# Five of eight one-hot buffers built on ScalarE instead of VectorE

**Profile.** How to read it: one execution, slowest core, us unless ns; L and a number is a source line. 1 busy time by engine, 2 the same in 40 slices (tenths; PEclk the granted TensorE clock), 3 DMA queues, 4 the chain that set the end, 5 groups by cost and what they waited for, 6 DMA issues and landing times.

```text
span 1330.2 us, 23488 instructions; the slowest of 8 cores (1313.8 to 1330.2 us)
## 1 busy us (share of the span) xinstructions
PE 1120.5 (84%) x8198; PEld 932.1 (70%) x8198; DVE 1134.1 (85%) x3578; ACT 353.8 (27%) x871; POOL 914.2 (69%) x1164
## 2 busy tenths in 40 slices
PE   3478799988988799978998898979998899888587
PEld 2356677867777687867786777768786777776575
DVE  2898999998999989999999999998999897775025
ACT  1314222150415131341315031513124131500003
POOL 0036779777878778787878787877868788787100
PEclk9756988987899879998899899997998789969767
DMA  9200101010101001010101010100101010100340
GB/s 305 81 31 18 33 2 51 14 38 19 42 23 35 23 13 51 2 48 10 42 23 39 19 43 23 31 27 13 41 9 38 19 39 15 39 11 7 122 151 32
DMA packets 81430, 53.96 MB, mean 41 GB/s; under 512 B 53408, under 2 KB 78112, under 8 KB 80288
## 3 DMA queue, kind: packets, MB, share of 16 engines
q1 hardware_dynamic: 81312, 52.47, 13.7%
HBM read 41.97 MB, written 10.49 MB: 39 GB/s over the span
## 4 chain that ended last, share of the span: by engine, by line
DVE 40%; PE 32%; POOL 11%; issue 10%; ACT 5%; DMA 1%; SPq 1%; DVEq 0%; POOLq 0%; ACTq 0%
PE ps_f L1580 8%; PE ps_a L1580 8%; PE ps_h L1580 7%; PE ps_u L1580 7%; DVE ring L1557 5%; DVE t_kk L1540 4%; DVE ps_u L1546 4%; POOL zr L716 3%; POOL t_dvk L741 3%; POOL t_dvk L747 2%; PE ps_s L1580 2%; POOL zr L712 2%; DVE scores L1205 2%; DVE topi L1162 1%; DVE gh L1300 1%
## 5 line engine op out<-in xcount | busy, mean ns | idle before, releaser
L741 POOL TENSOR_TENSOR t_dvk<-ring,decay 128x384 f32<-128x384 f32 x256 | 230.4, 900 | 196.7 <-DVE ring L1557 196.6
L1580 PE MATMUL ps_u<-t_kk,cst 128*128 128x384 f32 x512 | 251.2, 576 | 103.3 <-DVE t_kk L1540 101.8
L1580 PEld LDWEIGHTS ps_f<-zr,cst 128*128 128x128 f32 x2048 | 264.3, 207 | 18.9 <-issue 4.2
L1580 PE MATMUL ps_f<-zr,cst 128*128 128x96 f32 x2048 | 267.6, 290 | 0.0
L716 POOL TENSOR_TENSOR zr<-ring,r_t 128x256 f32<-128x256 f32 x256 | 215.3, 856 | 0.0
L1546 DVE TENSOR_TENSOR ps_u<-ps_u,behind 128x384 f32<-128x384 f32 x256 | 141.8, 554 | 75.8 <-PE ps_u L1580 75.6
L1580 PEld LDWEIGHTS ps_u<-t_kk,cst 128*128 128x128 f32 x512 | 86.9, 208 | 135.8 <-DVE t_kk L1540 130.8
L747 POOL TENSOR_TENSOR t_dvk<-t_dvk,vk 128x128 f32<-128x128 f32 x256 | 160.2, 626 | 24.8 <-POOL t_dvk L741 0.9
L1580 PEld LDWEIGHTS ps_h<-xh,wdown 128*128 128x128 f32 x1024 | 133.4, 208 | 37.4 <-ACT gh L946 32.4
L1580 PE MATMUL ps_h<-xh,wdown 128*128 128x128 f32 x1024 | 139.7, 294 | 21.0 <-ACT gh L946 20.9
L1540 DVE TENSOR_TENSOR t_kk<-ring,ps_k 128x384 f32<-128x384 f32 x256 | 139.6, 545 | 3.8
(11 more groups left out here) (274 smaller groups left out, 1706.2 us busy)
## 6 DMA issues: line engine op xcount, KB each, us to landing
vk<-v_scratch SPq DMA_DIRECT2D x128, 128.0 KB
x_in<-in_x SPq DMA_DIRECT2D x16, 256.0 KB, 2.8
wdown<-in_down SPq DMA_DIRECT2D x1, 4096.0 KB, 25.0
wup<-in_up SPq DMA_DIRECT2D x1, 4096.0 KB, 36.5
zr<-kept SPq DMA_DIRECT2D x3, 1024.0 KB, 7.7
cst<-in_params SPq DMA_DIRECT2D x1, 2651.5 KB, 10.7
kept_v<-xxx SPq DMA_DIRECT2D x16, 128.0 KB, 1.9
kept<-yr SPq DMA_DIRECT2D x32, 64.0 KB, 2.0
```

What stands on the lines that cost most here:

```text
L741: gp.tensor_tensor(v(t_dvk, 0, *STATE), state_after(j - 1), of_step(decay[turn.par], j), ALU.mult).then_inc(s_pd, 1)
L1580: return te.matmul(o, lhs, rhs, start=first, stop=last)
```

**Starting point.**

| What | Value |
|---|---|
| Time, median of 3 runs | 1331.59 us (1329.18 to 1361.63) |
| The profiled execution, its own time | 1331.95 us |
| Its span, slowest core (core 4) | 1330.2 us |
| Spans of the cores, granted clock | 1313.8 to 1330.2 us, 0.876 to 0.890 |
| VectorE (DVE) busy | 1134.1 us, 85% |
| TensorE matmul (PE) busy | 1120.5 us, 84% |
| GpSimd (POOL) busy | 914.2 us, 69% |
| ScalarE (ACT) busy | 353.8 us, 27% |
| Chain that ended last | DVE 40%, PE 32%, POOL 11%, issue 10%, ACT 5% |

**Computes.**

```python
def step(S, inp):                                   # once per token
    r_, w_, k_, v_, kk_, b_ = inp
    sab = einsum('bhvk,bhk->bhv', S, kk_)
    S = S * exp(w_) + sab[..., None] * b_ + v_[..., None] * k_
    y = einsum('bhvk,bhk->bhv', S, r_)
...
vals, best = top_k(all_scores, 10)
expert_idx = take_along_axis(all_indices, best)
scores = softmax(vals)
h = einsum('bsd,bshkd->bshk', x, W_down[expert_idx])
h = gelu(h) * scores
out = einsum('bshk,bshkd->bsd', h, W_up[expert_idx])
...
x = x + recurrent(xn) * silu(experts(xn))
```

**Change tried.** ScalarE makes `oh_a` for the chunks 0, 1, 2, 3 and 6 of each tile, in four quarters of 4 tokens each. For a token it computes |iota - high place| with one activation of 128 columns, the place coming in as a bias by partition; after a wait on its own semaphore one further activation of 512 columns turns the quarter into relu(1 - |.|), which is 1 where the two are equal and 0 elsewhere. The quarters are put into ScalarE's program at the slots `HIGH_AT` (negative ones lie in the tile before, -3 is slot 29), each behind the slot's Gelu. VectorE keeps chunks 4, 5 and 7 and all of `oh_e`. ScalarE makes one more small copy for each tile (`neg_hi`). Chunks made by ScalarE lie token by token in their buffer, the others with two tokens interleaved, so TensorE reads them with another step.

```diff
+HIGH_ON_ACT = (0, 1, 2, 3, 6)
+HIGH_AT = (-3, -2, -1, -1, 0, 1, 2, 3, 4, 7, 9, 10, 10, 12, 13, 14, 18, 19, 19, 20)
...
+            def high_quarter(u, quarter):
+                k, part = HIGH_ON_ACT[quarter // 4], quarter % 4
+                if quarter == 0:
+                    act.wait_ge(s_selc, u + 1)
+                if part == 0:
+                    need(act, s_s, NCH * u + k - 1)
+                for m in range(4 * part, 4 * part + 4):
+                    i = sc.activation(v(oh_a[k % 2], m * P, (1, P), n=SEL),
+                                      v(iota_e16, 0, (2, P), n=SEL), ACT.Abs, bias=v(neg_hi, k * CH + m, (1, 1), n=SEL))
+                i.then_inc(s_far, 1)
+                act.wait_ge(s_far, len(HIGH_AT) * u + quarter + 1)
+                o = v(oh_a[k % 2], 4 * part * P, (1, 4 * P), n=SEL)
+                sc.activation(o, o, ACT.Relu, bias=1.0, scale=-1.0).then_inc(s_high, 1)
...
+                            need(act, s_high, len(HIGH_AT) * t)
                             sc.copy(hi_t[:, :], v(ps_s[0], 0, (1, P), n=SEL))
+                            sc.activation(neg_hi[:, :], v(ps_s[0], 0, (1, P), n=SEL), ACT.Copy, scale=-1.0)
...
+                        for u, q in high_at(turn, jt):
+                            high_quarter(u, q)
...
-                ve.tensor_tensor(all_places(oh_a[k % 2], P), places(P), over_places(hi_t, k, P), ALU.is_equal)
+                if k not in HIGH_ON_ACT:
+                    ve.tensor_tensor(all_places(oh_a[k % 2], P), places(P), over_places(hi_t, k, P), ALU.is_equal)
...
             def weights(u, k):
 
                 pe.wait_ge(s_oh, NCH * u + k + 1)
+                by_act = k in HIGH_ON_ACT
+                if by_act:
+                    pe.wait_ge(s_high, len(HIGH_AT) * u + 4 * (HIGH_ON_ACT.index(k) + 1))
...
-                    lhs = v(oh_a[k % 2], (m // 2) * 2 * P + m % 2, (2, P), n=SEL)
+                    if by_act:
+                        lhs = v(oh_a[k % 2], m * P, (1, P), n=SEL)
+                    else:
+                        lhs = v(oh_a[k % 2], (m // 2) * 2 * P + m % 2, (2, P), n=SEL)
```

More of the change, by code:

```diff
@@ L303, in build @@
         w2_t = sb("w2_t", P, F16, SEL)
+        neg_hi = sb("neg_hi", P, F32, SEL)
         oh_a = [sb(f"oh_a{i}", CH * P, F16, SEL) for i in range(2)]
@@ L419, in build @@
         s_oh = sem("s_oh")
+        s_far = sem("s_far")
+        s_high = sem("s_high")
         s_s = sem("s_s")
@@ L822, in scores_in, with high_at @@
                 sc.copy(v(scores, 512 * half, (1, 512)), tile_bank(u)[:, :]).then_inc(s_scores, 1)
+            def high_quarter(u, quarter):
[11 more added lines that the diff above has]
+                sc.activation(o, o, ACT.Relu, bias=1.0, scale=-1.0).then_inc(s_high, 1)
+            def high_at(turn, jt):
+                return [(u, q) for u, gone in ((turn.t - 1, 0), (turn.t, 1)) if u in range(tiles)
+                        for q, at in enumerate(HIGH_AT) if at == jt - JT * gone]
             for turn in turns():
```

**After the run.** Change in run time: +3.0%.

The changed kernel takes 1367.80 us (median of 4 runs, 1362.57 to 1377.45), the kernel before beside it 1330.38 us. The ratio is 1.030, with a 95% interval of 1.022 to 1.038: slower by 3%.

The account below looks back on a forecast made before the run. VectorE and TensorE, run through in turn and both busy some 85% of the span, were taken to bound the scan. 34 us gained minus 16 us lost gave 18 us, some taken back by TensorE's work: 1314 us, range 1290 to 1337.

Parts of the forecast that it names:

- That VectorE and TensorE bound the scan, and that only part of the 64 us taken off VectorE would show: Scan steps: both engines busy some 85%; 40 of 64 high-place comparisons leave VectorE, 64 us, not all on the path.
- the gain at 34 us: Scan steps relieved of VectorE comparisons: 4.2 us gained a tile, 34 us over 8 tiles, before ScalarE's cost.
- By chunk: Gain per tile from comparisons off VectorE: chunk 0 1.6 us, chunk 1 0, chunks 2 and 3 0.8 each, chunk 6 1.0.
- That a piece would take 1.5 us on ScalarE, 6.2 us a chunk: ScalarE's added work, priced by the nearest rows: 1.5 us a quarter, 6.2 us a chunk, 250 us in all.
- That late Gelus would cost 2 us a tile, 16 us in all: Quarters of slots 7, 9 and 10 delay Gelus, and TensorE's ps_u behind expert products: 2 us a tile, 16 us.
- The strongest way to the other side: Quarters in slots 7 to 10 delay three or four Gelus: 48 us lost against 34, about 1345 us; no separate chance.

**Why the prediction was wrong.**

Some terms first. A slot is one step of the scan; a tile has 32 of them and there are 8 tiles. A piece is a quarter of one chunk's `oh_a`, made by ScalarE: four activations of 128 columns and one of 512.

**The main cause.** The kernel became slower because ScalarE's new pieces stand, in its program, ahead of Gelus that TensorE waits for in slots 8 to 13, and TensorE's product of the scan stands behind those waits; the waits also cost TensorE its clock. With exactly the same pieces put into other slots the kernel took 1299.8 us instead of 1367.8, at the same 643 us of ScalarE's time. With only the seven pieces of slots 7 to 14 added to the kernel before, and nothing taken off VectorE, it took 1413.9 us against 1331.2; with the other thirteen added instead, 1329.5 us.

**That VectorE and TensorE bound the scan, and that only part of the 64 us taken off VectorE would show:** right in kind. The comparisons that went had taken 62 us, and VectorE's busy time fell by 53 us. The prediction put the gain at 34 us, and with the pieces out of the way of the Gelus the kernel was 31.4 us faster than before (1331.15 - 1299.79). The agreement is partly luck. In that kernel the slots that hold the five comparisons, and those right behind them, shrank by 2.8 us a tile, 22 us in all, where 4.2 us a tile was forecast. Another 1.9 us a tile came in slots 4, 19, 20 and 26, from which nothing was taken; in slots 19, 20 and 26 the granted clock was higher than before (0.86, 0.79 and 0.88 against 0.72, 0.64 and 0.73). Whether the shorter steps brought the higher clock was not tried.

By chunk: for chunk 0, 1.6 us was forecast, and slot 30 shrank by 1.46 us, but slot 31 grew by 0.72 us; for chunk 1, 0 was forecast, and its slot changed by +0.16; for chunks 2 and 3, 0.8 each was forecast, and slots 8 and 10 shrank by 0.34 and 0.35 us with the pieces moved (slot 9 between them by 0.38); for chunk 6, 1.0 was forecast, and slot 21 shrank by 1.32 us in the changed kernel and by 0.97 us with the pieces moved. Slot 31's growth also came with chunks 0 and 6 alone on ScalarE, and not when ScalarE's work was added and VectorE's kept, so it came with the relief of VectorE, not with ScalarE's load. In the fourth tile one VectorE instruction in it, `ps_k<-neg_a,kk`, took 0.97 us instead of 0.29, while GpSimd made t_dvk beside it; in the kernel before, it had started only when that was nearly done. Why it took longer was not tried.

**That a piece would take 1.5 us on ScalarE, 6.2 us a chunk:** too low (6.2 / 4 is 1.56 in any case). It took 1.92 us, and (202.6 + 100.9) / 40 = 7.6 us a chunk. The price was taken from a copy of 254 ns that has no bias, while the 128-column activations with a bias by partition take 388 ns. The Trainium skill, in "ScalarE: Activation LUTs", section "What ACT_TABLE_LOAD costs", gives about 280 ns + 0.833 ns a column for such an activation, which is an estimate of 387 ns for 128 columns; the trace agrees, with 388 ns. That is a side matter: thirteen such pieces a tile, 188 us of ScalarE's time, cost nothing measurable when they were added to the kernel before in other slots.

**That late Gelus would cost 2 us a tile, 16 us in all:** this step failed, in its size. The prediction named the start of the place rightly, slots 7 to 10, where TensorE already waited 2.89 us for a Gelu. But slots 10, 13 and 14 together cost 9.0 us a tile, 68 us in all. The missing part has two sources.

First, the pieces add up where ScalarE has no idle time. The single piece of slot 7 raised the wait for slot 8's Gelu from 2.89 to 4.69 us; with it alone moved to slot 5, slot 10 went from 8.10 to 5.31 us and the kernel to 1349.9 us. The two pieces of slot 10 stand ahead of two table loads of 1.28 us, the decay's exponentials and slot 11's Gelu. With the three pieces of slots 9 and 10 moved, slot 13 went from 8.39 to 4.23 us.

Second, the prediction priced a late Gelu by its lateness alone and left out TensorE's clock. In slot 12 of the fourth tile TensorE was busy 0.91 of 3.82 us, and in slot 13 its granted clock was 0.50; the 16 expert products took 3.78 us instead of 1.95, and the scan's own product 1.49 instead of 0.91. Both stand in slot 13 and again in slot 14: 2 x (1.83 + 0.58) = 4.8 us of the 6.6 us by which these two slots of the fourth tile grew (8.22 + 6.98 against 4.36 + 4.24). In slot 10 of that tile the same two took 3.40 and 1.15 us instead of 2.05 and 0.81, which is 1.7 us of the 3.4 us by which it grew (7.73 against 4.34). One tile of the changed kernel bears this out for slot 14: in the seventh tile TensorE was as idle in slot 12, but the clock was full again in slot 14, and slot 14 took 4.69 us, against 6.98 or 6.99 in the five tiles before, at a clock of 0.61 or 0.62. For slots 10 and 13 the share is read from the lengths of the products alone.

**The strongest way to the other side**, Gelus pushed back by 6 us a tile and about 1345 us, was the way it went. It too counted lateness alone, and it fell 23 us short.

A worry that would have been idle: that Abs and Relu, put between other functions, would bring table loads. There are 24, 16, 16, 8, 8, 7, 1 and 1 loads by line in both kernels. The Trainium skill, in "ScalarE: Activation LUTs", section "Table sets: the hidden batching unit", says that cheap functions such as relu and abs are in every set, and the trace agrees.

**What to carry to other kernels.**

An engine that is idle 73% of the time can still have no room in the very stretch where others wait for it: before work is put on it, ask of each slot what stands behind it in program order, and who waits for that. The same pieces made the kernel 31 us faster or 37 us slower by their slots alone. And a wait that TensorE gets in a dense stretch should be priced with the clock it loses, not only with its length.

**What the runs showed of the hardware.**

A brief idleness of TensorE was paid for twice: in the changed kernel, behind a slot with 0.91 us of work in 3.82, the granted clock was 0.50 in the next slot and 0.62 in the one after, and the same matmuls took 1.9 times as long (3.78 against 1.95 us). It is no matter of the mean: the mean clock of the slowest core only fell from 0.876 to 0.849.

Being busy did not always give the clock back. In the kernel with the three pieces of slots 9 and 10 moved, one core stayed at 0.50 through slots 18 to 20 of the fourth tile, 16.1 us, with TensorE busy 15.6 us of them as the profile models it.

Cores that run one program on like data can divide by this. In that kernel the cores' spans were 1314.6 to 1317.3 us for three of them (mean clock 0.882 to 0.885) and 1333.6 to 1339.8 us for five (0.862 to 0.873), and the slot rows of cores 0 and 1 show the difference where one core had its full clock back and the other had not: slots 19 and 20 of the fourth tile took 4.14 and 3.55 us on core 1, and 6.03 and 4.99 us on core 0. The metric takes the slowest, so a stall that costs some cores the clock costs all of the kernel.
